# Two-layer graph kernel: source codes of four cells in one transfer, with semaphores of their own

## The edit

The source codes of a quad come in one transfer of 1 KB per partition, not in two of 512 bytes. The DRAM tensor of the codes is laid out as one run of cells over all groups, so that a quad can cover the end of one group and the start of the next; the transfer then waits for the codes of the later group. It is issued before the even pair's node rows, into a ring of three quads, and also waits until VectorE is done with the quad three places earlier. It signals one of three semaphores taken from the ones that stored the node rows earlier, and VectorE's one-hots wait for that one alone. TensorE's gathers still wait for the node rows. The last hunk but one moves a wait into a loop at the end of a layer.

```diff
-    rows = nc.dram_tensor("rows", (NG, 2, NB, 128), i16, kind="Internal").ap()
+    rows = nc.dram_tensor("rows", (2, NG * NB, 128), i16, kind="Internal").ap()
+        q_rb = q_sp[0:3]
         def parts_in(c):
-            return 32 * (c // RT + 1)
+            return 16 * (c // RT + 1)
         def pairs_in(c):
-            return 32 * (-(-(NG * NH - c % RT) // RT) + c // RT + 1)
+            return 16 * (-(-(NG * NH - c % RT) // RT) + c // RT + 1)
+        def rows_in(n, u):
+            last = NQUAD - 1 - (NQUAD - 1 - u) % 3
+            return 16 * (units(u % 3) + n * (last // 3 + 1) + u // 3 + 1)
...
-            def code_rows(to, g, n, part, s):
-                row = rows[g, n, part * HB:(part + 1) * HB, :].rearrange("b r -> (b r)")
-                eng.dma_start(to, row.unsqueeze(0).broadcast_to([128, HB * 128])).then_inc(s, 16)
+            def code_rows(to, u, n, s):
+                k1 = min((u + 1) * QC, NG * NB)
+                row = rows[n, u * QC:k1, :].rearrange("b r -> (b r)")
+                eng.dma_start(to[:, 0:(k1 - u * QC) * 128],
+                              row.unsqueeze(0).broadcast_to([128, (k1 - u * QC) * 128])).then_inc(s, 16)
 
             for c in range(NG * NH):
                 g, part = c // NH, c % NH
                 if c >= RT:
                     eng.wait_ge(q_ga, (c - RT + 1) * HB)
-                if part == 0:
-                    eng.wait_ge(q_rs, 16 * (g + 1))
-                code_rows(RB0[:, c % RT, :], g, 0, part, q_tc[c % RT])
+                    if c % 2 == 0:
+                        eng.wait_ge(q_ot, c // 2 - 2)
+                if c % 2 == 0:
+                    eng.wait_ge(q_rs, 16 * (min(c + 1, NG * NH - 1) // NH + 1))
+                    code_rows(RB0Q[:, c // 2 % 3, :], c // 2, 0, q_rb[c // 2 % 3])
...
             def quad_hots(u):
-                for c in range(2 * u, min(2 * u + 2, NG * NH)):
-                    eng.wait_ge(q_tc[c % RT], parts_in(c))
+                eng.wait_ge(q_rb[u % 3], rows_in(0, u))
...
             def quad_hots1(u):
-                for c in range(2 * u, min(2 * u + 2, NG * NH)):
-                    eng.wait_ge(q_tc[c % RT], pairs_in(c))
+                eng.wait_ge(q_rb[u % 3], rows_in(1, u))
```

More of the change, by code:

```diff
@@ L57 @@
 USTEP = 15
+NQUAD = -(-NG * NB // QC)
 KO, KU, KR, KH, KP = 3, 2, 3, 4, 4
@@ L507, in _ @@
                     eng.wait_ge(d_ga, (c - RT + 1) * HB)
-                code_rows(RB1[:, c % RT, :], g, 1, part, q_tc[c % RT])
+                    if c % 2 == 0:
+                        eng.wait_ge(q_ot, NQUAD + c // 2 - 2)
+                if c % 2 == 0:
+                    code_rows(RB1Q[:, c // 2 % 3, :], c // 2, 1, q_rb[c // 2 % 3])
                 b = part * HB
@@ L748, in rows_out @@
                 eng.wait_ge(q_row, 3 * (g + 1))
-                eng.dma_start(rows[g].rearrange("l b r -> b l r"), ROWT[g % 2]).then_inc(q_rs, 16)
+                eng.dma_start(rows[:, g * NB:(g + 1) * NB, :].rearrange("l b r -> b l r"), ROWT[g % 2]).then_inc(q_rs, 16)
             gate(0)
@@ L1655, in sums @@
                     next_section(n, p)
-                eng.wait_ge(l_acc[n], P * (2 * NSB) + 2 * BANKS)
+                    eng.wait_ge(l_acc[n], r2 + (2 * NSB + 2 * BANKS))
                 eng.sem_inc(l_end[n], 1)
```

## The program it belongs to

```python
def _L0_gnn_ref(X, edge_index, edge_types, W_data, b_data, W_control, b_control, W_self, b_self):
    src, dst = (edge_index[0], edge_index[1])
    Xs = X[src]
    m_data = Xs @ W_data.T + b_data
    m_ctrl = Xs @ W_control.T + b_control
    msg = jnp.where((edge_types == 0)[:, None], m_data, m_ctrl)
    agg = jax.ops.segment_sum(msg, dst, num_segments=X.shape[0])
    return jax.nn.relu(agg + (X @ W_self.T + b_self))

def _L1_gnn_ref(h, d, yes_no, gate_w, gate_b, yes_weight, no_weight, src, dst):
    p_dst = h @ gate_w[0, :dim]
    p_src = h @ gate_w[0, dim:]
    g = jnp.tanh(p_dst[dst] + p_src[src] + gate_b[0])
    yn = jnp.tanh(yes_no * yes_weight + (1.0 - yes_no) * no_weight)
    e = (g + yn) * 0.5 * d[dst] * d[src]
    return jax.ops.segment_sum(h[src] * e[:, None], dst, num_segments=n)

deg = jnp.maximum(jax.ops.segment_sum(jnp.ones(dst.shape, jnp.float32), dst, num_segments=12500), 1.0)
h = jnp.maximum(_layernorm(x, axis=-1), 0.0)
x = x + _L0_gnn_ref(h, edge_index, edge_type_2, ...)
h = jnp.maximum(_layernorm(x, axis=-1), 0.0)
x = x + _L1_gnn_ref(h, edge_index, deg ** (-0.5), edge_weight, ...)
return x
```

## The kernel as it stood

| | |
|---|---|
| time, median of 3 (lowest to highest) | 5357.81 us (5353.87 to 5358.26) |
| span of the profiled execution | 5342.8 us |
| TensorE matmul busy | 4455.7 us (83%) |
| VectorE busy | 4603.0 us (86%) |
| ScalarE busy | 3460.1 us (65%) |
| GpSimd busy | 3817.1 us (71%) |
| chain that ended last, by engine | POOL 32%; issue 11%; PE 3%; DVE 3%; DMA 2% |
| source one-hots, first layer (L1322) | x1030, 318.5 to 2703.9 us |
| source one-hots, second layer (L1780) | x515, 2859.1 to 5276.6 us |
| idle before L1780 | 5.0 us until a node-row transfer, 3.8 us issue |
| transfers of node rows in the chain, 2586 to 2701 us | 7.60, 5.14, 5.53, 5.90, 6.60, 4.06, 5.53, 5.31, 7.53 us |
| transfers of source codes | 1029 in each layer, 64.0 KB each |
| transfers of node rows | 1029 in each layer, 384.0 KB in the first, 132.0 KB in the second |

### Its profile

How to read it: one execution, slowest core, us unless ns; L and a number is a source line. 1 busy time by engine, 2 the same in 40 slices (tenths; PEclk the granted TensorE clock), 3 DMA queues, 4 the chain that set the end, 5 groups by cost and what they waited for, 6 DMA issues and landing times.

```text
span 5342.8 us, 127360 instructions
## 1 busy us (share of the span) xinstructions
PE 4455.7 (83%) x31712; PEld 3279.1 (61%) x31712; DVE 4603.0 (86%) x16293; ACT 3460.1 (65%) x12013; POOL 3817.1 (71%) x3917
## 2 busy tenths in 40 slices
PE   6588998989989888999867888888888888888886
PEld 4356666666666666666545666666666666666664
DVE  6888888888888888888677999999999999999997
ACT  5567777777777776777545665666666666666663
POOL 6777777777677776777725777777777777777774
PEclk9589999999999999999989999999999999999998
DMA  7777877878877777878866555655555555555556
GB/s 258 241 225 243 256 244 246 253 244 253 248 236 250 244 243 242 250 242 253 278 209 158 141 140 138 144 143 141 141 142 139 142 143 142 141 143 140 141 142 167
DMA packets 840072, 1053.69 MB, mean 197 GB/s; under 512 B 140570, under 2 KB 629182, under 8 KB 838846
## 3 DMA queue, kind: packets, MB, share of 16 engines
q1 hardware_dynamic: 706323, 784.94, 49.5%
q0 software_dynamic: 123392, 256.90, 19.0%
q10 hardware_dynamic: 9642, 3.71, 0.3%
HBM read 983.90 MB, written 61.12 MB: 196 GB/s over the span
## 4 chain that ended last, share of the span: by engine, by line
POOL 32%; issue 11%; PE 3%; DVE 3%; DMA 2%; ACT 0%; SPq 0%; DVEq 0%; ACTq 0%; POOLq 0%
POOL G L590 32%; PE PS L1116 1%; DMA HTB<-t0s 1%; PE PS L1107 0%; DMA NX<-t0s 0%; DVE OHF L1217 0%; PE PS L973 0%; DMA out<-OWF 0%; DMA HTB<-ini 0%; DVE ST L1206 0%; PE PS L961 0%; DMA OWF<-in_x 0%; DMA G<-t,IDX 0%; PE PS L933 0%; DVE G L1671 0%
## 5 line engine op out<-in xcount | busy, mean ns | idle before, releaser
L590 POOL DMA_INDIRECT G<-t,IDX x3840 | 3722.5, 969 | 1321.7 <-issue 1137.1
L730 ACT ACTIVATE OHF<-PS 128x384 bf16<-128x384 f32 x2058 | 1010.8, 491 | 517.6 <-PE PS L961 483.6
L973 PE MATMUL PS<-CDST,OHF 128*128 128x256 bf16 x6174 | 1019.7, 274 | 121.0 <-DVE CDST L1332 72.2
L822 ACT ACTIVATE ST<-PS,MV 128x1 f32<-128x1 f32 x2058 | 533.5, 259 | 627.5 <-DVE BB L1794 291.8
L973 PEld LDWEIGHTS PS<-CDST,OHF 128*128 128x128 bf16 x6174 | 594.8, 98 | 459.1 <-ACT OHF L730 123.7
L1107 PE MATMUL PS<-HTB,NX 128*128 128x129 f32 x4116 | 856.9, 291 | 13.3 <-DVE NX L1780 10.9
L1107 PEld LDWEIGHTS PS<-HTB,NX 128*128 128x128 f32 x4116 | 766.7, 197 | 163.2 <-issue 59.0
L841 ACT ACTIVATE OWF<-PS,ST 128x128 f32<-128x128 f32 x2058 | 737.8, 359 | 0.2
L1116 PE MATMUL PS<-CDST,OWF 128*128 128x256 f32 x1648 | 571.7, 430 | 168.4 <-ACT OWF L841 123.0
L833 ACT ACTIVATE ST<-ST,BASE 128x1 f32<-128x1 f32 x2058 | 587.0, 285 | 2.3
L1322 DVE TENSOR_SCALAR NX<-YN,PCODE 128x512 bf16<-128x512 int16 x1030 | 341.3, 373 | 282.7 <-issue 191.4
(11 more groups left out here) (237 smaller groups left out, 8121.9 us busy)
## 6 DMA issues: line engine op xcount, KB each, us to landing
HTB<-t SPq DMA_DIRECT2D x1029, 132.0 KB
HTB<-t0s SPq DMA_DIRECT2D x344, 384.0 KB
OWF<-t0s SPq DMA_DIRECT2D x343, 384.0 KB
NX<-t0s SPq DMA_DIRECT2D x342, 384.0 KB
YN<-rows SPq DMA_DIRECT2D x1029, 64.0 KB
NX<-rows SPq DMA_DIRECT2D x1029, 64.0 KB
G<-t,IDX POOLq DMA_INDIRECT x3840
t0s<-HTB SPq DMA_DIRECT2D x25, 384.0 KB, 3.5
```

The costliest lines, as they stand in the source:

```text
L590: eng.indirect_dma_start(out=G[:, k:k + width], out_offset=None, in_=table, in_offset=bass.IndirectOffsetOnAxis(ap=at, axis=0)).then_inc(s ...
L730: eng.activation(X0[:, k % KX, :, :].rearrange("p n w -> p (n w)"), PS[:, cell_bank(k), 0:384], ACT.Identity).then_inc(q_ev, 1)
L822: eng.activation(TH1[:, k % KW1:k % KW1 + 1], cell_slot(k)[:, D:D + 1], ACT.Tanh, bias=PDE[:, g % 2, b:b + 1]).then_inc(d_th, 1)
L973: ins = eng.matmul(PS[:, 4, 0:DW], X0[:, k % KX, n, :], CD0[:, k % KD, :], start=b == 0 and n == 0, stop=b == NB - 1 and n == 2)
```

## On the chip

Faster: a run takes 2.4% less time than it did.

The changed kernel takes 5226.39 us (median of four runs, 5222.83 to 5230.08), against 5358.03 us for the kernel before on the same chip: 131.6 us less, a ratio of 0.9756 with a 95% interval of 0.9737 to 0.9774. The two profiled executions have spans of 5342.8 and 5228.0 us. A launch of the changed kernel takes 1.8 us more than its span, so the profiled launch of the kernel before was some 13 us shorter than its median, and shorter than each of its four timed ones (5353.87 us and more).

The account below looks back on a forecast made before the run. The first layer was taken to be held by waits in a loop of gather, pair load and one-hots, not by a saturated engine. Gains of 85 us there and 3 us in the second layer gave 5358 - 88 = 5270 us, range 5220 to 5325.

Parts of the forecast that it names:

- The cause: First layer: VectorE's source one-hots need only codes but wait for 384 KB of node rows, 4 to 8 us in the chain.
- a ring which held the first layer: First layer: gather, load of a pair, one-hots and gather again wait on each other; no engine is saturated by its own work.
- The 191.4 us of VectorE's idle time: Part of VectorE's 273.5 us idle ahead of the source one-hots, called issue in the profile, taken for waiting on transfers too.
- The node rows were said to come early enough for TensorE: Node rows still come ten cells ahead, about 11.6 us, which was held to be enough for TensorE.
- The share that comes back: First layer: a bit over half of GpSimd's 151.5 us of waiting for TensorE was counted as gain, 85 us.
- The step that failed: First layer: gain set at 85 us, as TensorE, with some 47 us idle in 480, would then be over 95% busy.
- The ceiling: First layer: GpSimd's 151.5 us of waiting for TensorE is the most it can give before the fetches bound it.
- The idle time of VectorE: VectorE's waits ahead of the source one-hots, 273.5 us over 196 times, mean 1.4 us; nearly all was to go.
- The earlier issue of the codes: A quad's codes are issued one pair earlier than the last transfer waited for before, worth more than the 1.4 us mean wait.
- The second layer: It runs at GpSimd's pace already and its one-hots wait for 9 us; 3 us of gain were counted.
- The way to a slower kernel: At ten group ends SyncE holds node rows behind the later group's codes, 10 us lost each: 5400 us; slower, chance 0.04.

## Review

### Why the prediction was right, and what it mis-sized

**The cause was right.** It was said that VectorE's source one-hots read only the codes, but waited for 384 KB of node rows as well, and that this closed a ring which held the first layer. With semaphores of their own alone, codes in two transfers and as late as before, the kernel took 5225.0 us, as much as the full change gives (5226.4 us, from 5358.0). That wait is the main cause of the 131.6 us: in the first layer GpSimd waited 151.5 us for TensorE to free a slot before and 0.6 us after. Two smaller steps held as well. The 191.4 us of VectorE's idle time that end with nothing the profile shows were counted as this wait, and they fell to 1.0 us. The node rows were said to come early enough for TensorE, and it waited 0.7 us for them ahead of its gathers.

**The share that comes back was too low, and this is why 5270 us was forecast and 5226.4 measured.** The step that failed took 85 us, a bit over half of GpSimd's 151.5 us of waiting, because TensorE was busy for 433 of 480 us and would have to be over 95% busy. All that GpSimd could give came back. TensorE was busy for 445 of 480 us at 6.6% more fetches (373, not 350), and 95% is no bar either: in the stretch from 320 to 800 us of the changed kernel it was busy for 462 of 480 us, 96%, with 373 fetches too. With the stretches from 800 to 2240 us taken together, TensorE's busy time a matmul went from 1296.4 / 10590 = 122.4 ns to 1339.1 / 11213 = 119.4 ns, though one matmul of the largest group kept its mean of 274 and 273 ns: in the profile the matmuls overlap more, as their durations add up to 2.43 times the busy time before and 2.48 times after. A busy share that is read where the engine often waits is no floor.

**The ceiling was too high, by less.** 151.5 us were called the most that the first layer can give. A fetch that waits for a slot shows no 0.3 us of issue, and 101 more of them did after (3847, not 3746): issue grew by 30.7 us. With the second layer's few waits, the ceiling was 153.3 - 2.1 - 30.7 = 120.5 us. From the first to the last fetch of the first layer GpSimd took 2477.1 us, not 2593.2: 116.1 us less, which is the 120.5 us but for 4.5 us that the fetches themselves took longer (1893.0 us in all, not 1888.5). So the two errors were a ceiling 30 us too high and a share of a half where it was the whole.

**Part of the miss is in no trace.** The times differ by 131.6 us, the spans of the two profiled executions by 114.8 us, since the profiled launch of the kernel before was a short one. Of the 43.6 us between forecast and result, 26.8 us are seen in the traces; the other 16.8 us stay open.

**The idle time of VectorE** was said to vanish nearly wholly, 273.5 us. It fell from 281.6 to 63.7 us (all that stands ahead of those one-hots), since the codes' own transfer can be late too, by up to 3.0 us (57.7 us in all). It made no difference: with the codes as late as before it was 157 us at the same time of the kernel.

**The earlier issue of the codes** was counted as part of why the wait goes. With semaphores of their own it isn't needed. It is a second way to the same end, and the two don't add up: with VectorE still waiting for everything, the merged and earlier transfer took 5260.3 us, the same place in two transfers 5310.5 us, and the merged transfer placed just ahead of the odd pair's node rows 5376.1 us. How much of the 40 to 50 us between one transfer and two is packets and how much the second issue by SyncE stays open.

**The second layer** was counted at 3 us, since it already ran at GpSimd's pace; it became 3.9 us shorter.

**The way to a slower kernel**, SyncE held at the ends of groups by the codes of the later group, did not occur: SyncE waited for the storing of codes for 11.8 us before and 12.6 us after. Its price didn't add up either: ten losses of 10 us with the gain used up make 5458 us, not 5400.

### What to carry to other kernels

A semaphore that counts two transfers makes each consumer wait for the slower one: give a small transfer that another engine needs early its own semaphore, and issue it ahead of the large one, not between the large one and the gate that both wait for. When a wait is taken out of a ring, the gain ends at the next engine's own pace; that can be read beforehand as the idle time of that engine until a slot comes free, less its issue time for each such wait (here 151.5 us less 102 times 0.3 us, 120.9 us, and the stretch of the fetches became 116.1 us shorter). Don't discount it because another engine looks 90% busy in a stretch where it waits.

### What the hardware showed that was not expected

- The place of a 128 KB transfer in one queue, ahead of the even or the odd pair's node rows, was worth 5376.1 - 5260.3 = 116 us, nearly all in the 515 quads of the first layer, 0.22 us each, with the same bytes and packets (VectorE waited for both pairs' node rows in both kernels).
- A row fetch of GpSimd took 986 ns in the first layer after the change, with the DMA engines 84% busy, and 951 ns in the second, with them 56% busy. Whether the load makes the difference is not shown: the layers fetch from different tables, and within the first layer the mean hardly moved (982 ns at a share of 0.79 before, 984 ns at 0.87 in the stretch from 320 to 800 us after). The means are those of these groups (busy us, mean ns | idle before), after:

```profile
L604 POOL DMA_INDIRECT G<-t,IDX x373 | 367.7, 986 | 113.7 <-issue 113.7
...
L604 POOL DMA_INDIRECT G<-t,IDX x399 | 379.6, 951 | 121.6 <-issue 121.3 <-PE PS L947 0.3
```

- With 0.3 us of issue, that pace of 1.25 to 1.29 us a fetch now bounds both layers.
